# Decoder layer, one core: reordered value products, spreadings and sign counts

## The diff under test

On TensorE `project_v` does all blocks of the first contraction half and then all of the second, as one accumulation group for the bank. The cross scores of a step's first half go ahead of both spreadings of inverse sums. The third counts (sign counts against the third cut) of tiles 2 and 3 leave the end of ScalarE's step and go into the next step, behind its first two score copies and the copy of turned cross probabilities; the high part of the cross keys goes ahead of the second pair of cross exponentials. VectorE does the second half of `next_below` ahead of the low part of the self queries. Turning rows for the router, its logits and the routing stages stand elsewhere, most of the stages one step later, and two loads go ahead of the stores of blank pages.

```diff
--- before.py
+++ after.py
@@ -397,12 +397,12 @@
                 if p == FREE + 1:
 
                     sp.wait_ge(page_consts, 6)
+                    for b in range(B - 2):
+                        load_sorted(b)
                     for third in range(3):
                         rows = slice(third * BLANK * PAGE, (third + 1) * BLANK * PAGE)
                         sp.dma_start(x_pages[rows, :].rearrange("(n p) d -> p n d", p=P), blank[:]).then_inc(blank_sent, 16)
                     sp.dma_start(y_rows[EARLY_PAGES * PAGE:, :].rearrange("(n p) d -> p n d", p=P), blank[:, 0:PAGES - EARLY_PAGES, :]).then_inc(blank_sent, 16)
-                    for b in range(B - 2):
-                        load_sorted(b)
                 if p == SORT:
                     load_sorted(B - 2)
                 if FREE < p <= FREE + E:
@@ -526,7 +526,7 @@
                     nc.gpsimd.affine_select(out=earlier[:], in_=earlier[:], compare_op=ALU.is_gt, fill=0.0, base=0,
                                             pattern=[[1, P]], channel_multiplier=-1).then_inc(page_consts, 1)
                     nc.gpsimd.tensor_copy(steps_f[:], steps_i[:]).then_inc(page_consts, 1)
-                if p == SORT + 6:
+                if p == SORT + 7:
 
                     pool.wait_ge(blank_sent, 64)
                     for b in range(B - 1):
@@ -570,10 +570,10 @@
 
             def project_v(w, in0, in1, rows):
 
-                for c in range(NT):
-                    tok = slice(c * P, (c + 1) * P)
-                    nc.tensor.matmul(bank_a[:, tok], in0[:, tok], w[:, 2, 0, :], start=True, stop=False)
-                    last = nc.tensor.matmul(bank_a[:, tok], in1[:, tok], w[0:rows, 2, 1, :], start=False, stop=True)
+                for part, source in enumerate((in0, in1)):
+                    for c in range(NT):
+                        tok = slice(c * P, (c + 1) * P)
+                        last = nc.tensor.matmul(bank_a[:, tok], source[:, tok], w[0:(P, rows)[part], 2, part, :], start=(part == 0 and c == 0), stop=(part == 1 and c == NT - 1))
                 return last
 
             def scores(q_high, q_low, k_high, k_low, i, ready):
@@ -697,10 +697,8 @@
                     after(pe, os_ready, (old - 1) // 2)
                     nc.tensor.matmul(ok_ps, ones_col[:], row_ok[:], start=True, stop=True).then_inc(ok_summed, 1)
                 self_scores(p, 0)
-                if 0 <= p - SORT + 1 < B - 1:
-                    find_logits(p - SORT + 1)
                 turn_cross(p, 2 * c - 1)
-                if p == SORT + 3:
+                if p == SORT + 4:
                     count_places(0, 0, EARLY)
                 if weigh is not None:
                     for h in range(2):
@@ -710,6 +708,7 @@
                     if weigh % 2 == 0:
                         after(pe, os_ready, weigh // 2)
                     weigh_values(os_ps, vs_sb[:, weigh // 2 % 3], ps_T, weigh % 2).then_inc(pvs_done, 1)
+                cross_scores(p, 0)
                 n = spread_self(p)
                 if n is not None:
 
@@ -725,7 +724,6 @@
                     after(pe, vs_copied, pairs_before(p))
                     pe.wait_ge(qkx_ready, 2 * crossed_before(p))
                     spread_inverse(bank_a, invx[:, n % 2]).then_inc(invx_spread, 1)
-                cross_scores(p, 0)
                 turn_self(p, 0)
                 m, k = self_pair(p), cross_pair(p)
                 if m is not None:
@@ -766,6 +764,14 @@
                     last.then_inc(out_ready, 1)
                 self_scores(p, 1)
                 turn_cross(p, 2 * c)
+                b = p - SORT + 1
+                if 0 <= b < B - 1:
+
+                    pe.wait_ge(moe_loaded[b], 16)
+                    for h in range(2):
+                        pe.wait_ge(turned_s[h], 2 * NG)
+                        after(pe, turned_x[h], upto(2 * c + 1, 2 * NG))
+                    turn_rows(b, pt)
                 b = turning(p)
                 if b is not None:
 
@@ -804,14 +810,9 @@
                     pe.wait_ge(vx_copied, k + 1)
                     pe.wait_ge(wx_loaded[0], 16 * (k + 1))
                     project(bank_a, wx_pair, 0, x1_T[:, 0, :], x1_T[:, 1, :], P).then_inc(qx_proj, 1)
-                b = p - SORT + 2
+                b = p - SORT + 1
                 if 0 <= b < B - 1:
-
-                    pe.wait_ge(moe_loaded[b], 16)
-                    for h in range(2):
-                        pe.wait_ge(turned_s[h], 2 * NG)
-                        after(pe, turned_x[h], upto(2 * c + 1, 2 * NG))
-                    turn_rows(b, pt)
+                    find_logits(b)
                 if p in (DRAIN + 1, DRAIN + 2):
                     turn_page(p - DRAIN - 1)
 
@@ -927,6 +928,9 @@
                     copy_scores(new, 1)
                 if before is not None:
                     copy_turned_cross(2 * before + 1)
+                if soon is not None:
+                    count(soon, 2, 2)
+                    count(soon, 2, 3)
                 n = self_pair(p - 1)
                 if n is not None:
 
@@ -952,7 +956,7 @@
                 if crossing is not None:
                     exp_cross(2 * crossing, 0)
                     exp_cross(2 * crossing, 1)
-                if p == SORT + 1:
+                if p == SORT + 2:
                     route_exp(0, 0, EARLY)
                 if old is not None:
                     exp_self(old, 2)
@@ -977,6 +981,9 @@
                         count(cut, 1, i)
                 if crossing is not None:
                     copy_turned_cross(2 * crossing)
+                b = p - SORT + 1
+                if 0 <= b < B - 1:
+                    copy_x2(b, pt)
                 b = turning(p)
                 if b is not None:
 
@@ -991,28 +998,24 @@
                 if cut is not None:
                     count(cut, 2, 0)
                     count(cut, 2, 1)
+                if k is not None:
+
+                    act.wait_ge(kx_proj, k + 1)
+                    after(act, sx_ready, TP * k)
+                    nc.scalar.mul(kx_high[:], bank_b[:], SCALE["cross"]).then_inc(kx_high_ready, 1)
                 if crossing is not None:
                     exp_cross(2 * crossing + 1, 0)
                     exp_cross(2 * crossing + 1, 1)
                 if old is not None:
                     copy_turned_self(old, 2)
                     copy_turned_self(old, 3)
-                if cut is not None:
-                    count(cut, 2, 2)
-                    count(cut, 2, 3)
                 if k is not None:
 
-                    act.wait_ge(kx_proj, k + 1)
-                    after(act, sx_ready, TP * k)
-                    nc.scalar.mul(kx_high[:], bank_b[:], SCALE["cross"]).then_inc(kx_high_ready, 1)
                     act.wait_ge(qx_proj, k + 1)
                     nc.scalar.copy(qx_high[:], bank_a[:]).then_inc(qx_high_ready, 1)
                 if soon is not None:
                     exp_self(soon, 0)
                     exp_self(soon, 1)
-                b = p - SORT + 2
-                if 0 <= b < B - 1:
-                    copy_x2(b, pt)
 
             def copy_page(g):
                 act.wait_ge(page_turned, g + 1)
@@ -1399,18 +1402,18 @@
                     top(new, 1)
                 if crossing is not None:
                     maxima(2 * crossing)
-                if p == SORT + 1:
+                if p == SORT + 2:
                     centre(0, 0, EARLY)
-                if p == SORT + 2:
+                if p == SORT + 3:
                     rank_ties(0, EARLY)
-                if p == SORT + 3:
+                if p == SORT + 4:
                     split_choices(0, EARLY)
-                if p == SORT + 4:
+                if p == SORT + 5:
                     count_rows(0, 0, EARLY)
-                if p == SORT + 5:
+                if p == SORT + 6:
                     find_offsets(0)
                     list_experts(0)
-                if p == SORT + 6:
+                if p == SORT + 7:
                     weigh_choices(0, EARLY)
                 if low is not None:
                     next_below(low, 0)
@@ -1430,24 +1433,25 @@
                 tile = out_tile(p)
                 if tile is not None:
                     add_rows(tile, outs_before(p))
+                if low is not None:
+                    next_below(low, 2)
                 if m is not None:
                     rest_of_q(bank_a, qs_low, qs_high, qks_ready, qs_high_ready, m + 1)
                 if low is not None:
-                    next_below(low, 2)
                     pick(low)
                 if tile is not None and tile[2] == NT - 1:
                     normalise_rows(tile, outs_before(p))
                 if crossing is not None:
                     maxima(2 * crossing + 1)
-                if p == SORT + 1:
+                if p == SORT + 2:
                     find_best(0, 0, EARLY)
-                if p == SORT + 2:
+                if p == SORT + 3:
                     choose(0, 0, EARLY)
```

(6 more changed lines are left out.)

## The computation

```python
q, k, v = heads(x @ W_qkv.T)                       # self attention, 16 heads of 64
dots = einsum('bhid,bhjd->bhij', q, k) * d ** -0.5
thresh = top_k(dots, 51)[..., -1:]                 # 10% of 512 keys
attn = softmax(where(dots >= thresh, dots, -max))
x = layernorm(x + (attn @ relu(v)) @ W_out + b_out)

q, k, v = heads(x @ w_q), heads(ctx @ w_k), heads(ctx @ w_v)    # cross attention
x = layernorm(x + (softmax(q @ k.T * 64 ** -0.5) @ v) @ w_o + b_o)

routed = top2 of softmax(x @ gate_w.T), normalised # 8 experts
x = layernorm(x + sum_e routed_e * (silu(gate_e) * up_e) @ down_e)
```

## Where the time went without the edit

| what | value |
|---|---|
| time, median of 3 | 2151.51 us (2146.79 to 2153.34) |
| the profiled execution's own time | 2148.26 us |
| its span | 2146.5 us |
| busy: TensorE (PE) | 1618.2 us, 75% |
| busy: VectorE (DVE) | 1478.6 us, 69% |
| busy: ScalarE (ACT) | 1510.5 us, 70% |
| busy: GpSimd (POOL) | 325.1 us, 15% |
| mean granted TensorE clock | 0.87 of full speed |

### Profiler output for the unedited kernel

How to read it: one execution, slowest core, us unless ns; L and a number is a source line. 1 busy time by engine, 2 the same in 40 slices (tenths; PEclk the granted TensorE clock), 3 DMA queues, 4 the chain that set the end, 5 groups by cost and what they waited for, 6 DMA issues and landing times.

```text
span 2146.5 us, 36160 instructions
## 1 busy us (share of the span) xinstructions
PE 1618.2 (75%) x9826; PEld 1082.1 (50%) x9826; DVE 1478.6 (69%) x3704; ACT 1510.5 (70%) x3759; POOL 325.1 (15%) x1060
## 2 busy tenths in 40 slices
PE   3655655767787788788788887887769888888992
PEld 2433433444555455555555555555445556546892
DVE  3878988888887877768788877787773323352525
ACT  5878887878888888778788888776844333353671
POOL 1112121111111111111111111111200000031106
PEclk8777877879989999989899999898878898899996
DMA  3000000000000000100100001000000024211334
GB/s 101 14 11 8 25 10 9 16 19 19 18 27 17 18 14 16 31 16 16 33 16 19 16 16 33 14 16 18 9 9 13 18 71 153 84 57 32 95 92 130
DMA packets 58276, 72.44 MB, mean 34 GB/s; under 512 B 6288, under 2 KB 51088, under 8 KB 57744
## 3 DMA queue, kind: packets, MB, share of 16 engines
q1 hardware_dynamic: 54928, 61.11, 9.2%
q0 software_dynamic: 3072, 8.39, 1.3%
HBM read 50.47 MB, written 19.01 MB: 32 GB/s over the span
## 4 chain that ended last, share of the span: by engine, by line
PE 38%; issue 27%; DVE 23%; ACT 6%; POOL 3%; DVEq 2%; DMA 1%; POOLq 0%; SPq 0%; ACTq 0%
PE sc L585 6%; PE os_ps L599 6%; PE pt L591 5%; PE bank_b L765 4%; DVE next L1093 4%; PE ox_ps L599 3%; DVE below L1082 3%; DVE neg_max L1140 3%; DVE ps_sb L1131 2%; PE sc L839 2%; PE bank_a L576 2%; PE bank_a L575 2%; POOL y_pick L548 1%; DVE below L1090 1%; PE bank_a L609 1%
## 5 line engine op out<-in xcount | busy, mean ns | idle before, releaser
L871 ACT ACTIVATE side_unused<-s_sb,neg_cut 128x512 bf16<-128x512 f32 x512 | 366.2, 736 | 0.2 <-POOL neg_cut L470 0.2
L894 ACT ACTIVATE px_sb<-sc,neg_max 128x512 f32<-128x512 f32 x256 | 174.4, 692 | 193.2 <-DVE neg_max L1140 193.2
L1140 DVE TENSOR_REDUCE neg_max<-sc 128x1 f32<-128x512 f32 x256 | 164.4, 683 | 208.2 <-PE sc L585 208.0
L1131 DVE SCALAR_TENSOR_TENSOR ps_sb<-s_sb,found,ps_sb 128x512 f32<-128x512 f32 x256 | 181.4, 745 | 120.9 <-issue 87.7
L863 ACT ACTIVATE s_sb<-sc 128x512 f32<-128x512 f32 x256 | 150.9, 601 | 138.6 <-PE sc L585 138.5
L591 PE MATMUL pt<-ident,ps_sb 128*128 128x128 f32 x1024 | 152.5, 293 | 97.8 <-ACT px_T L906 51.0
L599 PE MATMUL os_ps<-ps_T,vs_sb 128*64 128x256 f32 x1024 | 183.4, 520 | 35.4 <-DVE rows_ok L1112 35.4
L875 ACT ACTIVATE side<-s_sb,neg_cut 128x512 bf16<-128x512 f32 x256 | 183.8, 727 | 22.1 <-POOL neg_cut L454 22.0
L591 PEld LDWEIGHTS pt<-ident,ps_sb 128*128 128x128 f32 x1024 | 117.4, 148 | 157.3 <-issue 92.3
L906 ACT COPY px_T<-pt 128x512 f32<-128x512 f32 x256 | 139.6, 600 | 78.2 <-PE pt L591 76.7
L591 PE MATMUL pt<-ident,px_sb 128*128 128x128 f32 x1024 | 168.0, 313 | 25.9 <-ACT px_sb L894 24.6
(11 more groups left out here) (228 smaller groups left out, 3476.1 us busy)
## 6 DMA issues: line engine op xcount, KB each, us to landing
ws_pair<-w_self SPq DMA_DIRECT2D x96, 128.0 KB, 2.1
wx_pair<-w_cross SPq DMA_DIRECT2D x96, 128.0 KB, 2.0
x_pages<-blank SPq DMA_DIRECT2D x3, 1664.0 KB, 12.4
x_page<-x_pages SPq DMA_DIRECT2D x39, 128.0 KB, 2.1
y_rows<-y_page SPq DMA_DIRECT2D x39, 128.0 KB, 1.7
w_gu<-w_gate_up SPq DMA_DIRECT2D x8, 512.0 KB, 4.7
x_T<-xT SPq DMA_DIRECT2D x4, 512.0 KB, 4.0
x_res<-x SPq DMA_DIRECT2D x4, 512.0 KB, 3.9
```

The lines of the kernel that those rows point to most:

```text
L871: ins = nc.scalar.activation(side_unused[:, i, :], s_sb[:, j, i, :], ACT.Sign, bias=neg_cut[:, j, c, i:i + 1], scale=1.0, accum_out=sides[ ...
L894: nc.scalar.activation(px_sb[:, k, :], sc[h][:], ACT.Exp, bias=neg_max[:, k:k + 1], scale=1.0, accum_out=sumx[:, pair % 2, at:at + 1]).the ...
L1131: nc.vector.scalar_tensor_tensor(out=ps_sb[:, i, :], in0=s_sb[:, g % RING, i, :], scalar=found[:, g % RING, 1, i:i + 1], in1=ps_sb[:, i, : ...
L1140: nc.vector.tensor_reduce(neg_max[:, k:k + 1], sc[h][:], AX.X, ALU.max, negate=True).then_inc(max_ready, 1)
```

## Expected

No engine is saturated: TensorE works through most of a step, then waits at its seam for VectorE and ScalarE. 2151.5 - 26 (value product) - 20 (seam) - 10 (cross scores, qs_high) = 2095 us, range 2050 to 2137.

## On the chip

The edit saved 6.0% of the run time.

| what | before | after |
|---|---|---|
| time, median of 4 | 2151.89 us | 2023.32 us (2017.6 to 2024.78) |
| ratio | | 0.9402, 95% interval 0.9377 to 0.9426 |
| the profiled execution's span | 2146.5 us | 2022.5 us |
| TensorE busy, mean granted clock | 1618.2 us, 0.870 | 1558.4 us, 0.882 |

The kernel is 6.0% faster, 128.6 us by the medians. VectorE and ScalarE are busy for as long as before (1472.2 and 1508.3 us): only waits went, and 60 us of TensorE.

The account below looks back on a forecast made before the run.

Parts of the forecast that it names:

- The value product: Cross value product on TensorE: fewer changes between 128 and 64 rows give back 43 us, some 26 on the path.
- The seam between steps: VectorE waited 71 us for kx_high, behind two counts and two exponentials on ScalarE; moving these is credited 20 us.
- The spreadings: Cross scores ahead of two spreadings (2 us), the stretch behind being TensorE's anyway; with the freed qs_high wait, 10 us.
- The order on VectorE: Freed wait for qs_high; together with the earlier cross scores 10 us, mostly in the cross-only part.
- The routing: Routing moves one step later, yet ends well before the pages: nothing gained.
- The named risk: Later spreadings and counts delay invx_wide, holding the next self projection on bank_a; time near 2170 us, chance of slower 0.06.

## Review

### Why the prediction was wrong: right in direction, every term too small

**The outcome.** The forecast was 2095 us (2050 to 2137) from terms of 26, 20, 10 and 0 us. The kernel takes 2023.32 us, a ratio of 0.9402 (0.9377 to 0.9426). No single cause carries the 128.6 us. Five reorderings do, and each was measured, alone on the kernel before or by putting it back in the kernel after. The two largest are ScalarE's part (51 us, of which one moved instruction alone brings 45) and the block order of the value product (45 us); the three that the forecast priced at 10 us or nothing brought 28, 25 and 19 to 27 us:

| part | forecast | measured |
|---|---|---|
| value product's block order, alone | 26 us | 45 us (0.9791) |
| ScalarE's part (kx_high and counts), alone | 20 us | 51 us (0.9761) |
| kx_high of it, alone | | 45 us (0.9791) |
| cross scores ahead of the spreadings, alone | 10 us with the next row | 25 us (0.9883) |
| second half of next_below ahead of qs_low, put back | | 19 us by ratios, 27 by medians |
| routing part, alone | 0 us | 28 us (0.9868) |

The ratios have intervals of about 0.004, 8 us, to either side. With ScalarE's part counted once, the parts sum to 169 us; the same sum by the spans of the profiled executions is 38.7 + 38.8 + 14.9 + 8.0 + 28.1 = 128.5 us, beside 124.0 for the whole. By stages the parts gained 92 us where both attentions run, against 86 for the whole, and 58 us with cross attention alone, against 46. So the gains overlap in part, and by how much is left open.

**The value product.** The step was: alternating 128 and 64 contraction rows costs 0.19 us a block, one change of row count is left where there were seven, 43 us of TensorE in all, 26 of them on the path. The mechanism was right; what failed is the discount to 26 us. With the new order alone the 32 cross products took 73.5 us of TensorE instead of 116.7, 43 us less, and the kernel gained 45 us (37 to 53): what TensorE saved arrived in full. That VectorE waits for TensorE behind this product was read from a row, but the size of the discount was not. That the 43 us came out is in part luck. Six changes fewer at 0.19 us are 1.1 us a product and not the forecast's 1.35; at the full clock it was 1.16 us (3.30 to 2.14). The rest came back mostly because four of the 32 products had run at the 1.2 GHz level, in 5.85 us each, which the forecast did not look at. The self product, with equal rows, did not change (65.8 and 66.1 us). The timeline of the kernel before also shows when a weight load starts in the cross product and in the self product:

```profile
1010.66 0.30 PEld L575 LDWEIGHTS bank_a<-wx_pair,ctx_T 128*128 128x128 f32 x2
1010.66 0.49 PE L575 MATMUL bank_a<-wx_pair,ctx_T 128*128 128x128 f32 x2
...
1057.15 0.30 PEld L575 LDWEIGHTS bank_a<-ws_pair,x_T 128*128 128x128 f32 x2
1057.26 0.39 PE L575 MATMUL bank_a<-ws_pair,x_T 128*128 128x128 f32 x2
```

With equal rows the load starts 0.11 us ahead of its product, under the one before; at a change of rows it starts with it. The Trainium skill, in "TensorEngine Tiling (Array Packing)", section "Key Properties", says that changing the tiling mode, and not only the tile, drains TensorE, and section "Tiling Modes" lists 128 and 64 rows as different modes. The trace agrees: 0.19 us a block at each change, and no load ahead of its product there.

**The seam between steps.** The step was: VectorE waits 71 us for kx_high, the high part of the cross keys that ScalarE makes, and 20 us are credited. What failed is the size: with that one ScalarE instruction of 0.6 us put ahead of two exponentials the kernel took 2115.0 us, 45 us less. VectorE's wait for kx_high (71.4 us before) went, and 53.1 us of waiting for qx_high, the high part of the cross queries, came in its place. The net 18 us are the smaller part of the gain. For the rest the trace offers this account, which no run tests by itself: the low part of the keys, 0.67 us on VectorE in 32 pairs (21 us), now runs inside a former wait, and kx_high itself, 0.6 us in 32 pairs (19 us), stands where ScalarE had waited for the maxima (193.2 us of such waits before, 144.5 with the move, beside 29.9 us that kx_high now waits for TensorE). The two sign counts at the end of ScalarE's step, named in the forecast beside kx_high, brought 6 us together with it, within the uncertainty. The credit of less than a third of the wait had no row behind it.

**The spreadings.** The step was that TensorE has the same work in either order, so putting the cross scores ahead of the two spreadings of inverse sums is worth little. What failed is that the same work takes the same time and meets the same waits. Alone the move gave 25 us; in its profiled execution 13.3 of 14.9 us were in the stage with cross attention alone. TensorE is the busiest engine there (339.9 of 418.8 us, VectorE and ScalarE 175.6 and 187.6), and with the move the same instructions took 331.0 us of it, the mean granted clock rising from 0.86 to 0.88, while its idle time fell from 78.9 to 74.5 us. So two thirds of the gain in that stage are work done faster. Which wait brought the higher clock is not shown, nor why the ratios say 25 us where the two spans say 14.9.

**The order on VectorE.** The kernel after finds the second half of the rows' next values (`next_below`) before it makes qs_low, the low part of the self queries. The forecast saw in this only a freed wait for qs_high, part of 10 us. With the old order put back into the kernel after, the time is 19 us (by ratios) to 27 us (by medians) longer. TensorE's wait for GpSimd's row_ok between 520 and 1460 us is 48.3 us with the old order and 13.6 us with the new. What failed is that this wait was not followed back to the order that feeds it, though it was TensorE's longest there (54.1 us in the kernel before). The order has a price that the forecast did not have either: TensorE now waits 55.8 us for qs_low before the self value product, and the 32 self value products, half of them behind such a wait, take 92.1 us instead of 66.4. It falls mostly in the self part alone, which is 5 us longer by it.

**The routing.** The step was "ends well before the pages: nothing". It asked only if the routing's end is late and not where its pieces stood. Alone the routing part gave 28 us. Three times TensorE had turned rows at a step's end and begun the next step with products that need the copies of them; in one case it idled 6.22 us, and over the 20 us around this the granted clock was 0.52. Without this the stretch of three turnings took 62.3 us instead of 83.9, but the steps behind it took 11.3 us longer, and the profiled execution was only 8.0 us shorter. The 28 us of the ratio are therefore shown, and that stretch as their cause only in part. Two loads were moved in the same run and were not told apart from the steps; in the trace of before TensorE waited 4.0 us for a load of sorted rows once.

**The named risk.** The late spreadings were to hold up the self projection through invx_wide, ScalarE's copy of the second spreading, and end near 2170 us. With the move alone ScalarE's waits for both spreadings rose from 49.3 to 77.8 us, but the kernel was faster (2132.0 us).

### What to carry to other kernels

When several in-order engines are each busy 70 to 80% and none is saturated, start the price of a move from the whole wait that it ends and from the work that it puts into another engine's wait, and discount only by what a row shows. Here two discounts without a row, and three parts priced at little or nothing, made the error. Follow the longest wait of the busiest engine back through every engine to the instruction whose place could change, and read each stretch that a diff touches, also the pieces that seem to be off the path. In an accumulation whose parts have different numbers of contraction rows, do all blocks of one part before those of the next.

### What the runs showed of the hardware that was not expected

- A wait of TensorE is paid again behind it. In the kernel before, the logits behind an idle time of 6.22 us took 3.58 us where they take 1.85 us at 2.4 GHz, with a mean granted clock of 0.52 over the 20 us around. In the kernel after, self value products behind waits of 3.1 to 4.9 us for qs_low took 3.4 to 3.8 us where they take 1.95 us at 2.4 GHz. It works the other way too: the products of self attention's probabilities and values (1024 instructions, same work), whose waits became shorter, had a mean of 520 ns before and 444 ns after, with the mean granted clock of the kernel up from 0.870 to 0.882. The Trainium skill, "TensorE: Matmul & The Clock Gate", section "What's actually happening", says that an idle array falls to half its clock and needs activity to come back; the trace agrees, by the numbers above.
- Where 128 and 64 contraction rows alternate, a block of two instructions takes 0.415 us, and 0.224 us with equal rows, at the full clock.
